# Scattering weighted expert rows with an add into the output, in a one-layer kernel with eight experts

## The chip, the cores and the metric

The kernel runs on one core of one Trainium2 chip. The metric is device time in microseconds (us) from the first to the last instruction of one execution, lower is better. The reference is a plain JAX function; the kernel computes the same output in float32, with matmuls split into pairs of float16 numbers.

## What is computed

One layer over x of 16 sequences x 512 tokens x 256 channels (8192 tokens). First a token mixer: normalised and modulated rows, three projections, a causal convolution of 4 taps, a gated recurrence over time, a projection back, a per-sequence gain `ga`, and the sum with x, called x1 here. Then a layer of 8 experts, of which each token uses two:

```python
h = _layernorm(x1) * (1 + cb) + sb
probs = softmax(logits(h)); rw, sel = top_k(probs, 2)      # per token
comb = sum(one_hot(sel, 8) * rw[..., None], axis=1)
h1 = gelu(einsum('nc,efc->enf', h, w1)); y = einsum('enf,ecf->enc', h1, w2)
out = x1 + gb * einsum('enc,ne->nc', y, comb)              # gb: one row of 256 per sequence
```

## The kernel before

It has four stages, each a block of programs for SyncE (SP, which issues most DMAs), GpSimd (POOL, which issues the indirect DMAs), ScalarE (ACT), VectorE (DVE) and TensorE (PE). Each engine runs its own program in order; semaphores join them. A helper `count` makes a semaphore with so many increments a round, and `.at(i)` is its value when round i is done.

1. *Setup* loads and splits weights.
2. *The mixer* (sequences b = 0 to 15, one step each, software pipelined: a step works on the sequences t+2 to t-2). x lies whole in the tile `X`, and POOL adds the mixer's result to it there (L561), so `X` becomes x1. The normalised rows for the experts are put into `h2`, the router picks two experts, and two tag columns go beside the 256 channels: the token's number and its first expert (L833, L834). POOL scatters the rows with 8 indirect DMAs a step into `sorted_x` in HBM, one region per expert (L539). Logits and top two are kept (L836, L837). The steps are a loop of two with a few unrolled at both ends.
3. *The experts* go over `sorted_x` in `BLOCKS` = 71 blocks of 256 rows. The end of a region is filled up from the tile `padding`, and 7 spare blocks are filled too (L510, L515); tables say from which row and for which expert each block is. The programs are steps i, with slot s = i % 2 for the buffers:
   - SP, step i: wait for `rows_t` and `tag_ok` of block i-2, read the row number, load block i into `xin[s]` (L1048 to L1053).
   - PE, step i: wait for the rows of block i+1 and transpose them (4 transposes, L1151); the hidden layer of block i (24 matmuls, L1164 to L1166); the output layer of block i-1 (24 matmuls, L1180 to L1182), at whose end it sets `y_ok`.
   - ACT, step i: high half of block i+1 (L1071), gelu of block i in two halves (L1077), and the copy of the finished block i-1 from PSUM into `yo` (L1083), which sets `y_sb`.
   - DVE, step i: low half of block i+1 (L1104), its tags (L1109), the split of the gelu of block i (L1120, L1124), and the row numbers `index` of block i (L1130), which waits for the scatter of block i-2 (`y_out`).
   - POOL, step i: two indirect DMAs that write the block into `expert_y`, which has one row for each token and choice (L1038).
4. *The combine stage*: for each sequence it loads 2 x 512 rows of `expert_y` and the gain row, scales (ACT, L1207), adds the second (DVE, L1218), multiplies by the gain (L1222), adds to `X` (POOL, L1235) and stores (SP, L1250).

Of the kernel before, what the change touches and what calls it, by code (L numbers as in the profile page):

```python
# [18 lines left out]
ALU = mybir.AluOpType  # L19
# [15 lines left out]
ROW = C + 2  # L35
# [6 lines left out]
ARENA = 15056  # L42
# [21 lines left out]
def build(nc, x, wi, wf, wg, conv_i, conv_f, conv_f_rows, gnorm, wo, gamma, beta, gate, w12, c_t, wmod, out):  # L64
    with ExitStack() as ctx:
# [16 lines left out]
        expert_y = nc.dram_tensor("expert_y", [2 * N + (E + SPARE) * BLK, C], F32, kind="Internal").ap()  # L82


        X = sb("X", [P, TILES, C])
# [23 lines left out]
        logits = sb("logits", [P, TILES, E])  # L109
        top = sb("top", [P, TILES, 2])  # L110
        tokens = sb("tokens", [P, J])
        scale_y = sb("scale_y", [P, M])
        prob = sb("prob", [P, 2, TILES])
# [23 lines left out]
        def flat(ap):  # L137
            return ap.rearrange("p a b -> p (a b)")

# [245 lines left out]
        dead_end = at[0]  # L385
# [12 lines left out]
        logit_b, top_b = place(at, [J, E]), place(at, [J, E])  # L398
        slots_f = place(at, [2 * J])
        slots_b = place(at, [2 * J], I32)  # L400
        assert at[0] <= KEPT_AT
        tp, prj = bank[0:2], bank[2:4]
# [11 lines left out]
        padding = place(at, [(E + SPARE) * SUB, ROW])  # L414
        after_padding = at[0]
        assert at[0] <= mixer_end
        spread = place(at, [TILES, E])
        ratio = place(at, [TILES])
        denom = place(at, [TILES])

        skipped, row, which_f = (place(at, [BLOCKS]) for _ in range(3))
# [5 lines left out]
        assert at[0] <= dead_end  # L427
# [5 lines left out]
        ga_in, cs_in, stage_in = count("ga_in", 16), count("cs_in", 16), count("stage_in", 16)  # L433
        stage_scaled, stage_lo = count("stage_scaled", 2), count("stage_lo", 1)
# [20 lines left out]
        kept, pick_f = count("kept", 2), count("pick_f", 2)  # L455
# [3 lines left out]
        tagged = count("tagged", 3)  # L459
        scattered = count("scattered", 16 * 2 * J)  # L460

        def steps(eng, step, ahead=2, behind=1):


            for t in range(-1, 2 * behind):
                step(t, t % 2)
            with eng.Fori(behind, (B - ahead) // 2) as half:
                for s in range(2):
                    step(2 * half + s, s)
            for t in range(B - ahead, B + 2):  # L470
                step(t, t % 2)

        def has(n):

            return not isinstance(n, int) or 0 <= n < B

        with nc.Block() as block:

            @block.sync
            def _(sp):  # L480
                def step(t, s):
                    n, a, b, c = t + 2, t + 1, t, t - 1
                    if has(t + 3):
                        x_in.wait(sp, n)
                        sp.dma_start(X[:, bass.ds((t + 3) * J, J), :],
                                     x[bass.ds((t + 3) * T, T), :].rearrange("(j p) c -> p j c", p=P)
                                     ).then_inc(x_in.sem, 16)
# [19 lines left out]
                steps(sp, step, ahead=4)  # L507
                sp.wait_ge(padding_ok, 2)

                sp.dma_start(sorted_x[E * REGION:E * REGION + SPARE * BLK, :].rearrange("(s p) c -> p s c", p=P),  # L510
                             padding[:, E * SUB:(E + SPARE) * SUB]).then_inc(padded, 16)
                sp.wait_ge(free_ok, 1)
                for e in range(E):
                    first = sp.value_load(free_i[0:1, e:e + 1], min_val=0, max_val=E * REGION - BLK)
                    sp.dma_start(sorted_x[bass.ds(first, BLK), :].rearrange("(s p) c -> p s c", p=P),  # L515
                                 padding[:, e * SUB:(e + 1) * SUB]).then_inc(padded, 16)
                sp.wait_ge(padded, 16 * (E + 1))

            @block.gpsimd
            def _(pool):  # L520
# [12 lines left out]
                def step(t, s):  # L533
# [17 lines left out]
                    if has(d):  # L551
                        slot_ok.wait(pool, d)
                        tagged.wait(pool, d)
                        settle()
                        scatter(h2[s], range(SOON))
                    if has(b):
# [3 lines left out]
                        xb = X[:, bass.ds(b * J, J), :]  # L560
# [23 lines left out]
            def _(act):  # L584
# [6 lines left out]
                def step(t, s):  # L591
                    n, a, b, c = t + 2, t + 1, t, t - 1

                    def normalise(j):

                        nc.scalar.activation(h2[1 - s][:, j, 0:C], flat(X[:, bass.ds(c * J + j, 1), :]), ACT.Identity,
# [57 lines left out]
                    if has(n):  # L654
# [4 lines left out]
                        for j in range(J):  # L659
                            nc.scalar.activation(xn[:, j], flat(X[:, bass.ds(n * J + j, 1), :]), ACT.Identity,  # L660
# [13 lines left out]
                    if has(a):  # L674
                        square(a, 0)
                        tanh(1)

                steps(act, step, behind=2)

            @block.vector  # L680
            def _(dve):
# [32 lines left out]
                def clear_padding(half):  # L714

                    x1_ok.wait(dve, B - 1)
                    tiles = (E + SPARE) * SUB // 2
                    nc.vector.memset(padding[:, half * tiles:(half + 1) * tiles], 0.0).then_inc(zeroed, 1)

                def step(t, s):  # L720
                    n, a, b, c, d = t + 2, t + 1, t, t - 1, t - 2
                    last_routed = isinstance(t, int) and t == B
                    if last_routed:
                        clear_padding(0)
# [56 lines left out]
                    if has(n):  # L781
                        statistics(n, lambda j: flat(X[:, bass.ds(n * J + j, 1), :]), x_in, bns1, stats1, mv1, moments1)
# [18 lines left out]
                    if has(b):  # L801
                        statistics(b, lambda j: flat(X[:, bass.ds(b * J + j, 1), :]), x1_ok, bns2, stats2, mv2, moments2)
                    if has(a):
                        recurrence(a, 0)
                    if last_routed:
                        clear_padding(1)
                    if has(c):
# [9 lines left out]
                        for j in range(J):  # L817
                            top_ok.wait(dve, c, j + 1)
                            settle()
                            nc.vector.max_index(picks[:, j], top_b[:, j], logit_b[:, j]).then_inc(picked.sem, 1)  # L820
                        picked.wait(dve, c)
# [14 lines left out]
                        nc.vector.tensor_copy(logits[:, bass.ds(c * J, J), :], logit_b).then_inc(kept.sem, 1)  # L836
                        nc.vector.tensor_copy(top[:, bass.ds(c * J, J), :], top_b[:, :, 0:2]).then_inc(kept.sem, 1)  # L837
# [5 lines left out]
                    if last_routed:  # L843

                        dve.wait_ge(zeroed, 2)
                        tagged.wait(dve, B - 1)
                        nc.vector.memset(padding[:, :, C + 1], -1.0).then_inc(padding_ok, 1)
                        nc.vector.tensor_scalar(padding[:, :, C], number[:, 0:(E + SPARE) * SUB], float(P), tokens[:, 0:1],
                                                ALU.mult, ALU.add).then_inc(padding_ok, 1)

                steps(dve, step, behind=2)
# [24 lines left out]
                nc.vector.tensor_copy(which, which_f[0:1]).then_inc(table_ok, 1)  # L876

# [102 lines left out]
        at = [0]  # L980
        xin = [place(at, [SUB, ROW]) for _ in range(2)]
        tag = [place(at, [2, SUB]) for _ in range(2)]
        second = [place(at, [SUB]) for _ in range(2)]
        index = [place(at, [SUB], I32) for _ in range(2)]
        xh = [place(at, [M, BLK], F16) for _ in range(2)]
# [5 lines left out]
        assert at[0] <= after_padding  # L991
# [3 lines left out]
        expert_dve = sem("expert_dve")  # L995
        spread_ok, exp_ok = sem("spread_ok"), sem("exp_ok")
        rows_in = [count(f"rows_in{s}", 16) for s in range(2)]
        y_out = [count(f"y_out{s}", 16 * SUB) for s in range(2)]
        tag_ok, second_ok, index_ok = count("tag_ok", 1, 2), count("second_ok", 1), count("index_ok", 1)
        rows_t = count("rows_t", 1, 2)  # L1000
# [4 lines left out]
        y_ok, y_sb = count("y_ok", 1, 2), count("y_sb", 1, 2)  # L1005
# [22 lines left out]
        with nc.Block() as block:  # L1028

            @block.gpsimd  # L1030
            def _(pool):
                def step(i, s, half):

                    pool.wait_ge(index_ok.sem, index_ok.at(i))
                    pool.wait_ge(y_sb.sem, y_sb.at(i))
                    pool.sem_inc(pool_settled, 1)
# [9 lines left out]
            def _(sp):  # L1046
                def step(i, s, half):
# [10 lines left out]
            def _(act):  # L1058
                act.sem_inc(x_hi.sem, 2)
                act.sem_inc(gelu_ok.sem, 4)  # L1060
                act.sem_inc(y_sb.sem, 2)
                act.wait_ge(spread_ok, 2)
                nc.scalar.activation(flat(spread), flat(spread), ACT.Exp).then_inc(exp_ok, 1)
                nc.scalar.activation(ratio, ratio, ACT.Exp).then_inc(exp_ok, 1)
                nc.scalar.preload_act_table(ACT.Gelu)

                def step(i, s, half):
# [11 lines left out]
                    if exists(i - 1):  # L1079
                        act.wait_ge(y_ok.sem, y_ok.at(i - 1))  # L1080
                        if reuses(i - 1):
                            act.wait_ge(y_out[1 - s].sem, y_out[1 - s].at(half - 2 + s))
# [3 lines left out]
                block_steps(act, step, -1, BLOCKS + 1)  # L1086

            @block.vector
            def _(dve):
# [4 lines left out]
                link = linker(dve, expert_dve)  # L1094

                nc.vector.tensor_tensor(spread, logits[:], top[:, :, 0:1].to_broadcast([P, TILES, E]),
                                        ALU.subtract).then_inc(spread_ok, 1)
# [201 lines left out]
```

## Time and profile before

| | |
|---|---|
| runs | 1117.10, 1114.80, 1116.48 us (median 1116.48) |
| span of the profiled execution | 1117.3 us; no other time of that execution is listed, the nearest run is 1117.1 |
| PE, DVE, ACT, POOL busy | 78%, 72%, 42%, 45% of the span |
| granted TensorE clock, mean | 0.863 of full speed |
| DMA | 112.18 MB, 100 GB/s over the span |

A share over the whole span says little, since the stages have different limits; it has to be read stage by stage. A granted clock of 1.00 is 2.4 GHz, 0.50 is 1.2 GHz.

### The profile page before, as it was taken

How to read it: one execution, taken by the hardware profiler on the slowest of the kernel's cores; microseconds unless marked ns; L12 is line 12 of the kernel's file. 1: busy time of each engine (PE TensorE's matmuls, PEld its weight loads, DVE VectorE, ACT ScalarE, POOL GpSimd, SP SyncE). 2: the span in 40 equal slices, each digit the busy share in tenths (PEclk: the TensorE clock that was granted, in tenths of full speed). 3: DMA queues.
4: the chain of work that ended last, by engine and by line, in shares of the span. 5: the costliest groups of instructions: out<-in, count | busy, mean ns of one | idle time of the engine just before them, and what ended most of it. 6: DMA issues, size and time to landing. Idle time of an engine off the chain costs nothing. (4 is left out here: it accounts for less than half of the span.)

```text
span 1117.3 us, 23737 instructions
## 1 busy us (share of the span) xinstructions
PE 866.8 (78%) x6272; PEld 652.3 (58%) x6273; DVE 804.8 (72%) x2046; ACT 466.6 (42%) x826; POOL 504.5 (45%) x460
## 2 busy tenths in 40 slices
PE   4789898788898888798421999999999999994000
PEld 2356455555455555455310888889888888993000
DVE  4578999989999899998652555555555555552997
ACT  2456555455445455444211343344443343341432
POOL 1024765556665556675752233333333333332454
PEclk9788988888998888998755999999999999998555
DMA  4211122222212222211226333333333333323996
GB/s 133 83 53 53 39 81 86 76 80 89 66 61 76 75 85 85 71 38 57 85 83 164 87 94 94 94 91 87 92 93 94 90 94 94 94 85 99 348 347 220
DMA packets 82349, 112.18 MB, mean 100 GB/s; under 512 B 9280, under 2 KB 69184, under 8 KB 82320
## 3 DMA queue, kind: packets, MB, share of 16 engines
q1 hardware_dynamic: 69360, 76.31, 24.0%
q0 software_dynamic: 12960, 35.54, 8.8%
q8 instruction: 11, 0.18, 0.1%
q14 instruction: 18, 0.15, 0.0%
HBM read 63.88 MB, written 47.94 MB: 100 GB/s over the span
## 5 line engine op out<-in xcount | busy, mean ns | idle before, releaser
L1038 POOL DMA_INDIRECT expert_y<-arena x142 | 140.1, 987 | 282.0 <-ACT arena L1083 241.6
L539 POOL DMA_INDIRECT sorted_x<-arena x128 | 130.3, 1018 | 63.2 <-issue 35.4
L1165 PE MATMUL bank<-arena,WEH 128*128 128x256 f16 x568 | 155.4, 274 | 0.0
L1164 PE MATMUL bank<-arena,WEH 128*128 128x256 f16 x568 | 155.4, 274 | 0.0
L1166 PE MATMUL bank<-arena,WEL 128*128 128x256 f16 x568 | 155.3, 273 | 0.0
L1180 PE MATMUL bank<-WEH,arena 128*128 x568 | 155.0, 273 | 0.0
L1182 PE MATMUL bank<-WEH,arena 128*128 x568 | 154.8, 273 | 0.0
L1181 PE MATMUL bank<-WEL,arena 128*128 x568 | 154.8, 273 | 0.0
L1077 ACT ACTIVATE arena<-bank 128x512 f32<-128x512 f32 x142 | 84.8, 597 | 93.1 <-PE bank L1166 93.1
L1120 DVE TENSOR_SCALAR arena<-arena 128x512 f16<-128x512 f32 x142 | 60.6, 427 | 73.6 <-ACT arena L1077 69.6
L1083 ACT ACTIVATE arena<-bank 128x512 f32<-128x512 f32 x71 | 42.4, 597 | 150.1 <-PE bank L1182 150.1
L916 PE MATMUL bank<-ones,arena 128*128 128x1 f32 x256 | 52.7, 336 | 61.1 <-ACT arena L589 61.1
L883 PE MATMUL bank<-arena,WFH 128*128 128x512 f16 x256 | 97.2, 380 | 0.3 <-DVE arena L778 0.3
L884 PE MATMUL bank<-arena,WFH 128*128 128x512 f16 x256 | 96.9, 378 | 0.0
L885 PE MATMUL bank<-arena,WFL 128*128 128x512 f16 x256 | 96.8, 378 | 0.0
L791 DVE SCALAR_TENSOR_TENSOR arena<-arena,conv 128x512 f32<-128x512 f32 x96 | 88.9, 988 | 6.2 <-ACT arena L647 6.2
L1124 DVE SCALAR_TENSOR_TENSOR arena<-arena 128x512 f16<-128x512 f32 x142 | 91.3, 684 | 0.0
L916 PEld LDWEIGHTS bank<-ones,arena 128*128 128x128 f32 x256 | 51.4, 307 | 64.7 <-ACT arena L589 51.9
L1104 DVE SCALAR_TENSOR_TENSOR arena<-bank,arena 128x512 f16<-128x512 f32 x71 | 49.1, 691 | 36.6 <-ACT arena L1071 36.5
L544 POOL TENSOR_TENSOR arena<-arena,minus_half 128x4 f32<-128x4 f32 x16 | 17.5, 1095 | 121.7 <-DVE arena L739 121.7
L1218 DVE SCALAR_TENSOR_TENSOR arena<-arena,prob 128x256 f32<-128x256 f32 x64 | 58.1, 967 | 17.1 <-ACT arena L1207 17.1
L1151 PE MATMUL bank<-ident,arena 128*128 128x128 f32 x284 | 43.6, 277 | 29.3 <-DMA arena<-sorted_x 29.3
(179 smaller groups left out, 2110.3 us busy)
## 6 DMA issues: line engine op xcount, KB each, us to landing
arena<-sorted_x SPq DMA_DIRECT2D x71, 258.0 KB, 3.0
arena<-expert_y SPq DMA_DIRECT2D x32, 512.0 KB, 5.7
X<-in_x SPq DMA_DIRECT2D x16, 512.0 KB, 5.0
arena<-in_w SPq DMA_DIRECT2D x16, 512.0 KB, 3.4
out_x<-X SPq DMA_DIRECT2D x16, 512.0 KB, 4.2
arena<-mod_rows SPq DMA_DIRECT2D x32, 128.0 KB, 4.9
arena<-mod_rows SPq DMA_DIRECT2D x16, 256.0 KB, 4.5
expert_y<-arena POOLq DMA_INDIRECT x142, 2.4
```

Source lines behind the costliest of these rows:

```text
L539: pool.indirect_dma_start(sorted_x, bass.IndirectOffsetOnAxis(ap=slots_b[:, i:i + 1], axis=0), buffer[:, i % J], None).then_inc(scattered. ...
L883: nc.tensor.matmul(dst, wh, hh[:, k, first:first + T], start=i == 0, stop=False)
L884: nc.tensor.matmul(dst, wh, hl[:, k, first:first + T], start=False, stop=False)
L885: last = nc.tensor.matmul(dst, wl, hh[:, k, first:first + T], start=False, stop=i == len(ways) - 1)
L916: last = nc.tensor.matmul(ssq[:, j:j + 1], sq[:, m, j * P:(j + 1) * P], ones[:, 0:1], start=m == 0, stop=m == M - 1)
L1038: pool.indirect_dma_start(expert_y, bass.IndirectOffsetOnAxis(ap=index[s][:, t:t + 1], axis=0), yo[s][:, t], None).then_inc(y_out[s].sem, 16)
L1164: nc.tensor.matmul(dst, WEH[:, cols], xh[s][:, m], start=m == 0, stop=False)
L1165: nc.tensor.matmul(dst, WEH[:, cols], xl[s][:, m], start=False, stop=False)
L1166: last = nc.tensor.matmul(dst, WEL[:, cols], xh[s][:, m], start=False, stop=m == M - 1)
L1180: nc.tensor.matmul(dst, gh[r][:, f, tok], WEH[:, cols], start=f == 0, stop=False)
L1181: nc.tensor.matmul(dst, gh[r][:, f, tok], WEL[:, cols], start=False, stop=False)
L1182: last = nc.tensor.matmul(dst, gl[r][:, f, tok], WEH[:, cols], start=False, stop=f == FC - 1)
```

## The change

The combine stage is taken out. The mixer stores x1 into the output itself. A row in `sorted_x` grows from 258 to 516 words: 256 channels, 4 tags (token, first expert, and the two probabilities, now computed in the mixer), and the gain row of its sequence, which SP loads into `h2` with 4 DMAs a step. In the expert stage DVE, not ACT, takes the result out of PSUM and multiplies it by the row's weight and the gain row, and POOL scatters it with an add into the output. A scatter waits until all blocks of the experts before have landed. The mixer's steps are all written out, and x lives in a ring of 6 sequences. The padding tile shrinks to one block of 256 rows, which is written 15 times.

```diff
@@ SP, mixer
+                    if has(c):
+                        x1_ok.wait(sp, c)
+                        sp.dma_start(out[c * T:(c + 1) * T, :].rearrange("(j p) c -> p j c", p=P), x_slot(c)
+                                     ).then_inc(x1_out[c % 2].sem, 16)
+                        scattered.wait(sp, c - 2)
+                        for j in range(J):
+                            sp.dma_start(h2[c % 2][:, j, GAIN:ROW], mod_rows[c:c + 1, 3 * C:4 * C].to_broadcast([P, C])
+                                         ).then_inc(gain_in[c % 2].sem, 16)
...
+                for n in range(SPARE):
+                    sp.dma_start(sorted_x[E * REGION + n * BLK:E * REGION + (n + 1) * BLK, :].rearrange(
+                        "(s p) c -> p s c", p=P), padding).then_inc(padded, 16)
@@ DVE, mixer: nine operations for the probabilities in place of the two copies into logits and top
+                nc.vector.tensor_tensor(below, top_b, top_b[:, :, 0:1].to_broadcast([P, J, E]), ALU.subtract)
...
+                nc.vector.tensor_scalar(folded, folded, -S2, S2, ALU.mult, ALU.add).then_inc(folded_ok.sem, 1)
+                nc.vector.reciprocal(inverse, folded).then_inc(inverse_ok.sem, 1)
+                nc.vector.tensor_reduce(inverses, inverse, AX.X, ALU.add).then_inc(inverses_ok.sem, 1)
...
@@ SP, expert stage, step i
-                    sp.dma_start(xin[s], sorted_x[bass.ds(first, BLK), :].rearrange("(s p) c -> p s c", p=P)
+                    sp.dma_start(xin[s], sorted_x[bass.ds(first, BLK), 0:GAIN].rearrange("(s p) c -> p s c", p=P)
                                  ).then_inc(rows_in[s].sem, 16)
+                    sp.wait_ge(y_sb.sem, y_sb.at(i - 2))
+                    sp.dma_start(gain[s], sorted_x[bass.ds(first, BLK), GAIN:ROW].rearrange("(s p) c -> p s c", p=P)
+                                 ).then_inc(gains_in[s].sem, 16)
@@ ACT, expert stage
-                        nc.scalar.activation(flat(yo[1 - s]), y_bank[1 - s][:], ACT.Copy,
-                                             scale=1 / S2).then_inc(y_sb.sem, 1)
@@ DVE, expert stage, the end of step i
+                    if exists(i - 1):
+                        r = 1 - s
+                        dve.wait_ge(weight_ok.sem, weight_ok.at(i - 1))
+                        dve.wait_ge(y_ok.sem, y_ok.at(i - 1))
+                        dve.wait_ge(gains_in[r].sem, gains_in[r].at(half - 1 + s))
+                        if reuses(i - 1):
+                            dve.wait_ge(y_out[r].sem, y_out[r].at(half - 2 + s))
+                        for t in range(SUB):
+                            nc.vector.scalar_tensor_tensor(yo[r][:, t], y_bank[r][:, t * C:(t + 1) * C],
+                                                           weight[r][:, t:t + 1], gain[r][:, t], ALU.mult,
+                                                           ALU.mult).then_inc(y_sb.sem, 1)
@@ POOL, expert stage
+                    if reuses(i):
+                        landed = [pool.value_load(added[r][0:1, bass.ds(i, 1)], min_val=16 * SUB,
+                                                  max_val=16 * SUB * BLOCKS) for r in range(2)]
+                        for r in range(2):
+                            pool.wait_ge(y_out[r].sem, landed[r])
...
-                        pool.indirect_dma_start(expert_y, bass.IndirectOffsetOnAxis(ap=index[s][:, t:t + 1], axis=0),
-                                                yo[s][:, t], None).then_inc(y_out[s].sem, 16)
+                        pool.indirect_dma_start(out, bass.IndirectOffsetOnAxis(ap=index[s][:, t:t + 1], axis=0),
+                                                yo[s][:, t], None, compute_op=ALU.add).then_inc(y_out[s].sem, 16)
```

## Rows read from the trace of the kernel before

**Rows 1.** Windows: us; busy (instructions) of PE, PEld, DVE, ACT, POOL; clock; DMA share; GB/s

```profile
0.00:553.00 553.00, 453.79 (x2528) 283.20 (x2529) 474.74 (x1299) 270.58 (x468) 300.09 (x275) 0.87 0.23 74
553.00:608.00 55.00, 6.62 (x52) 5.96 (x52) 24.21 (x95) 3.49 (x7) 26.77 (x28) 0.50 0.43 121
608.00:1018.00 410.00, 406.37 (x3692) 363.16 (x3692) 229.29 (x573) 164.70 (x287) 137.23 (x139) 0.99 0.32 90
1026.00:1117.30 91.30, 0.00 (x0) 0.00 (x0) 76.58 (x80) 27.27 (x64) 37.53 (x16) 0.50 0.91 299
```

**Rows 2.** Timeline, one block of the expert stage: start, us, engine, line, operation

```profile
801.83 0.16 DVE L1109 COPY arena<-arena 128x4 f32<-128x4 f32 x1
802.89 0.38 SPq L1052 DMA_DIRECT2D arena<-sorted_x  x1
...
805.38 0.27 PE L1182 MATMUL bank<-WEH,arena 128*128 x1
805.49 0.60 PE L1151 MATMUL bank<-ident,arena 128*128 128x128 f32 x4
805.78 0.60 ACT L1083 ACTIVATE arena<-bank 128x512 f32<-128x512 f32 x1 [2.11 <-PE bank L1182]
...
811.18 0.60 PE L1151 MATMUL bank<-ident,arena 128*128 128x128 f32 x4
```

**Rows 3.** The row loads of the expert stage (line L1052), issue to landing

```profile
DMA to landing us min/median/max: 2.7/3.0/3.3
```

**Rows 4.** Timeline, mixer: the float32 operation on a 128x256 PSUM tile

```profile
349.01 1.66 DVE L778 SCALAR_TENSOR_TENSOR arena<-bank,arena 128x256 f32<-128x256 f32 x4
```

**Rows 5.** Timeline: what SP does between a wait's end and an issue, and between issues

```profile
582.11 0.25 DVE L848 TENSOR_SCALAR arena<-number,tokens 128x30 f32<-128x30 f32 x1
582.39 0.40 SPq L510 DMA_DIRECT2D sorted_x<-arena  x1
...
589.95 9.23 SPq L515 DMA_DIRECT2D sorted_x<-arena  x8
```

**Rows 6.** PE alone in a mixer step by windows; a wait, 60 to 550 us

```profile
369.00:371.00 2.00, 0.00 (x0) 0.88 0.14 25
371.00:373.00 2.00, 0.41 (x2) 0.50 0.96 294
...
380.00:381.00 1.00, 1.00 (x8) 0.62 0.00 0
```

```profile
PE bank L916 <- ACT arena L589: 60.0, 15, 4.7
```

**Rows 7.** PE where the expert stage begins: first transposes, and windows

```profile
611.21 1.11 PE L1151 MATMUL bank<-ident,arena 128*128 128x128 f32 x4 [28.87 <-DMA arena<-sorted_x]
```

```profile
616.00:617.00 1.00, 1.00 (x9) 0.86 0.67 206
617.00:618.00 1.00, 1.00 (x12) 1.00 0.66 120
```

**Rows 8.** The scatters of the expert stage: timeline, and issue to landing

```profile
801.51 0.96 POOL L1038 DMA_INDIRECT expert_y<-arena  x1 [3.37 <-ACT arena L1083]
802.78 0.96 POOL L1038 DMA_INDIRECT expert_y<-arena  x1 [0.30 <-issue]
```

```profile
DMA to landing us min/median/max: 2.4/2.4/3.7
```

**Rows 9.** Timeline of a mixer step: dependent small operations, and L705 beside POOL

```profile
348.43 0.22 DVE L768 TENSOR_REDUCE arena<-arena 128x8 f32<-128x64 f32 x1
348.78 0.17 DVE L771 CAST arena<-arena 128x8 int32<-128x8 f32 x1
...
367.45 2.70 DVE L705 SCALAR_TENSOR_TENSOR arena<-arena 128x512 f32<-128x512 f32 x1 [0.44 <-issue]
...
367.57 2.02 POOL L577 TENSOR_TENSOR WEL<-arena,WEH 128x1024 f32 x1
```

**Rows 10.** Padding between mixer and experts: its DMA issues (KB each, us to landing)

```profile
sorted_x<-arena SPq DMA_DIRECT2D x8, 258.0 KB, 5.1
...
sorted_x<-arena SPq DMA_DIRECT2D x1, 1806.0 KB, 8.5
```

More of the change, by code:

```diff
@@ L398, in build @@
         logit_b, top_b = place(at, [J, E]), place(at, [J, E])
+        below, folded, inverse = (place(at, [J, E]) for _ in range(3))
+        inverses, partition, first_p, second_p = (place(at, [J]) for _ in range(4))
         slots_f = place(at, [2 * J])
@@ L412, in build @@
         at = [0]
-        padding = place(at, [(E + SPARE) * SUB, ROW])
+        padding = place(at, [SUB, ROW])
         after_padding = at[0]
         assert at[0] <= mixer_end
[L417 to L421, printed above, removed]
+        at = [mixer_arena_end]
+        skipped, row, which_f, first, spare, done = (place(at, [BLOCKS]) for _ in range(6))
         reached, jumps = place(at, [BLOCKS, E]), place(at, [BLOCKS, E])
@@ L426, in build @@
         from_row, which = (place(at, [BLOCKS], I32)[0:1] for _ in range(2))
-        assert at[0] <= dead_end
+        added = [place(at, [BLOCKS], I32) for _ in range(2)]
+        assert at[0] <= KEPT_AT
         table_dve, table_ok, padding_ok, padded = map(sem, ("table_dve", "table_ok", "padding_ok", "padded"))
@@ L458, in build, with steps @@
         own_rank, slot_f, slot_ok = count("own_rank", 2), count("slot_f", 1), count("slot_ok", 1)
-        tagged = count("tagged", 3)
+        tagged = count("tagged", 5)
         scattered = count("scattered", 16 * 2 * J)
[L462 to L470, printed above, removed]
+        def steps(eng, step):
+            for t in range(-1, B + 2):
                 step(t, t % 2)
         def has(n):
-            return not isinstance(n, int) or 0 <= n < B
+            return 0 <= n < B
         with nc.Block() as block:
@@ L503, in step @@
                                      ).then_inc(cs_in.sem, 16)
+                    if has(c):
[6 more added lines that the diff above has]
+                                         ).then_inc(gain_in[c % 2].sem, 16)
                 sp.dma_start(X[:, J:2 * J, :], x[T:2 * T, :].rearrange("(j p) c -> p j c", p=P)
                              ).then_inc(x_in.sem, 16)
-                steps(sp, step, ahead=4)
+                steps(sp, step)
                 sp.wait_ge(padding_ok, 2)
-                sp.dma_start(sorted_x[E * REGION:E * REGION + SPARE * BLK, :].rearrange("(s p) c -> p s c", p=P),
-                             padding[:, E * SUB:(E + SPARE) * SUB]).then_inc(padded, 16)
+                sp.dma_start(out[N:N + BLK, :].rearrange("(s p) c -> p s c", p=P), padding[:, :, GAIN:ROW]
+                             ).then_inc(padded, 16)
+                for n in range(SPARE):
+                    sp.dma_start(sorted_x[E * REGION + n * BLK:E * REGION + (n + 1) * BLK, :].rearrange(
+                        "(s p) c -> p s c", p=P), padding).then_inc(padded, 16)
                 sp.wait_ge(free_ok, 1)
                 for e in range(E):
[L514 to L517, printed above, removed]
+                    begin = sp.value_load(free_i[0:1, e:e + 1], min_val=0, max_val=E * REGION - BLK)
+                    sp.dma_start(sorted_x[bass.ds(begin, BLK), :].rearrange("(s p) c -> p s c", p=P), padding
+                                 ).then_inc(padded, 16)
+                sp.wait_ge(padded, 16 * (1 + SPARE + E))
+                for s in range(2):
+                    x1_out[s].wait(sp, B // 2 - 1)
             @block.gpsimd
@@ L553, in step @@
                         tagged.wait(pool, d)
+                        gain_in[s].wait(pool, d // 2)
                         settle()
@@ L676, in step @@
                         tanh(1)
-                steps(act, step, behind=2)
+                    if has(c):
+                        below_ok.wait(act, c)
+                        nc.scalar.activation(flat(folded), flat(below), ACT.Tanh, scale=0.5).then_inc(folded_ok.sem, 1)
+                steps(act, step)
             @block.vector
@@ L820, in step @@
                             nc.vector.max_index(picks[:, j], top_b[:, j], logit_b[:, j]).then_inc(picked.sem, 1)
+                        folded_ok.wait(dve, c - 1, 1)
+                        top_ok.wait(dve, c)
+                        nc.vector.tensor_tensor(below, top_b, top_b[:, :, 0:1].to_broadcast([P, J, E]),
+                                                ALU.subtract).then_inc(below_ok.sem, 1)
                         picked.wait(dve, c)
@@ L843, in step @@
                     if last_routed:
-                        dve.wait_ge(zeroed, 2)
+                        dve.wait_ge(zeroed, 1)
                         tagged.wait(dve, B - 1)
                         nc.vector.memset(padding[:, :, C + 1], -1.0).then_inc(padding_ok, 1)
-                        nc.vector.tensor_scalar(padding[:, :, C], number[:, 0:(E + SPARE) * SUB], float(P), tokens[:, 0:1],
-                                                ALU.mult, ALU.add).then_inc(padding_ok, 1)
-                steps(dve, step, behind=2)
+                        nc.vector.tensor_copy(padding[:, :, C], tokens[:, 0:SUB]).then_inc(padding_ok, 1)
+                steps(dve, step)
                 table_link = linker(dve, table_dve)
@@ L876, in _ @@
                 nc.vector.tensor_copy(which, which_f[0:1]).then_inc(table_ok, 1)
+                table_link(nc.vector.tensor_tensor(jumps, reached, nblk.unsqueeze(1).to_broadcast([P, BLOCKS, E]),
+                                                   ALU.mult))
+                table_link(nc.vector.tensor_reduce(first, jumps, AX.X, ALU.add))
+                table_link(nc.vector.tensor_tensor(spare, number[:], first, ALU.subtract))
+                table_link(nc.vector.tensor_tensor(spare, spare, reached[:, :, E - 1], ALU.mult))
+                table_link(nc.vector.tensor_tensor(done, first, spare, ALU.add))
+                for s in range(2):
+                    table_link(nc.vector.tensor_scalar(added[s], done, float(1 - s), None, ALU.add))
+                    table_link(nc.vector.tensor_scalar(added[s], added[s], 1, None, ALU.arith_shift_right))
+                    table_link(nc.vector.tensor_scalar(added[s], added[s], 16.0 * SUB, 16.0 * SUB, ALU.mult, ALU.max))
             @block.tensor
@@ L977, in _ @@
                 steps(pe, step)
[L980 to L983, printed above, removed]
+        at = [after_padding]
+        xin = [place(at, [SUB, GAIN]) for _ in range(2)]
+        gain = [place(at, [SUB, C]) for _ in range(2)]
+        tag = [place(at, [TAG, SUB]) for _ in range(2)]
         index = [place(at, [SUB], I32) for _ in range(2)]
+        weight = [place(at, [SUB]) for _ in range(2)]
         xh = [place(at, [M, BLK], F16) for _ in range(2)]
@@ L1004, in build @@
         g_hi, g_lo = count("g_hi", 2, 2), count("g_lo", 2, 2)
-        y_ok, y_sb = count("y_ok", 1, 2), count("y_sb", 1, 2)
+        y_ok, y_sb = count("y_ok", 1, 2), count("y_sb", 2, 2)
         def block_steps(eng, step, first=0, end=BLOCKS):
@@ L1078, in step @@
                                                  scale=1 / S2).then_inc(gelu_ok.sem, 1)
[L1079 to L1082, printed above, removed]
-                        nc.scalar.activation(flat(yo[1 - s]), y_bank[1 - s][:], ACT.Copy,
-                                             scale=1 / S2).then_inc(y_sb.sem, 1)
-                block_steps(act, step, -1, BLOCKS + 1)
+                block_steps(act, step, -1)
             @block.vector
@@ L1113, in step @@
                         dve.wait_ge(tag_ok.sem, tag_ok.at(i))
-                        nc.vector.tensor_scalar(second[s], tag[s][:, 1], which_f[:, bass.ds(i, 1)], float(N),
-                                                ALU.not_equal, ALU.mult).then_inc(second_ok.sem, 1)
+                        if reuses(i):
+                            dve.wait_ge(y_out[s].sem, y_out[s].at(half - 1))
+                        nc.vector.tensor_copy(index[s], tag[s][:, 0]).then_inc(index_ok.sem, 1)
+                        dve.wait_ge(y_sb.sem, y_sb.at(i - 2))
+                        nc.vector.scalar_tensor_tensor(weight[s], tag[s][:, 1], which_f[:, bass.ds(i, 1)], tag[s][:, 3],
+                                                       ALU.not_equal, ALU.mult).then_inc(second_ok.sem, 1)
                         for n in range(2):
```

182 lines of the change are left out of this document (68 added, 114 removed).

## The prediction, written before the changed kernel ran

> **What bounds the kernel now.** I began with the busy time by stage [rows 1]. The mixer takes 553 us, the padding and tables after it 55, the expert stage 410, and the combine stage 91.3; the 8 us left are the last scatters. In the expert stage PE is busy 406.4 of 410 us at a clock of 0.99: PE bounds it. The combine stage has no matmul; DVE is busy 76.6 of its 91.3 us.
>
> Next the timeline of one block [rows 2]. The transposes L1151 start at 805.49 and again at 811.18: 5.69 us of PE work a block. ACT's copy L1083, which needs the last matmul of a block (805.38), starts at 805.78, while PE is already in the next block's transposes. To be seen: nothing waits for that copy but the scatter.
>
> Then the row loads. The load issued at 802.89 is released by the tags of a block (L1109, 801.83) and is for the transposes of 811.18, 8.29 us later. It lands in 3.0 us [rows 3]. So it has 5.3 us to spare, and the steady state never waits for it.
>
> **The change part by part: the new wait on SP.** In step i SP now loads the rows of block i, then waits for `y_sb` of block i-2, then loads the gains of block i. What is queued behind that wait is SP's step i+1, with the rows of block i+1. `y_sb` of block i-2 is set at the end of DVE's step i-1, after `y_ok`, the last thing that PE does in its step i-1. And PE's step i begins with the transposes of block i+1. So PE cannot begin a step until a load has landed that was issued after its step before was over. This is a closed ring, walked once a block: output layer, weighting on DVE, SP's wait and two issues, landing, transposes, hidden layer, output layer. The double buffers do not open it, since SP works through one program.
>
> What it adds to PE's 5.69 us, term by term:
> - From the moment PE would go on to DVE's start: 0.25, from ACT's 0.29 (805.49 to 805.78) [rows 2]. I take it that DVE is through with its splits by then, as it is now (the output layer of the block before gives it time).
> - Two operations on 128x256 out of PSUM. L778 takes 1.66 for four [rows 4], so 0.83 for two; with the end of the second I take 0.9.
> - SP from the semaphore to the gains' issue: 0.03 where a wait alone lay between (L848 ends 582.36, L510 at 582.39) [rows 5], 0.90 where a value had to be loaded from SBUF too (L1109 ends 801.99, L1052 at 802.89) [rows 2]. The gains' address uses the value already loaded: 0.2, near the first.
> - From the gains' issue to that of the rows, which needs such a value: L515 does just this, 8 issues in 9.23 us, or (9.23 - 0.38)/7 = 1.26 each [rows 5].
> - Landing: 2.7 to 3.3 alone [rows 3]. The 256 KB of gains, issued 1.26 us before, take 0.88 us at the 299 GB/s of the combine stage [rows 1], so they are mostly gone. I take 3.1; the upper bound is 3.0 + 0.88 = 3.9.
>
> Sum: 0.25 + 0.9 + 0.2 + 1.26 + 3.1 = 5.7 us a block. The same from the other side: the issue moves from 802.89 to 811.18 + 0.25 + 0.9 + 0.2 + 1.26 = 813.79, 10.9 us later, of which 5.3 were spare. Bounds: 5.1 (with 0.83, 0.03 and 2.7) and 7.2 (with 0.9 for SP and 3.9). The ring is walked for the rows of blocks 3 to 70, 68 times: 388 us.
>
> **The clock.** PE now idles about 5.5 us in each block. In the mixer it idles 60.0 us in 15 waits at L916, 4.0 us each. In the step of these rows the clock drops inside that idle time, between 369 and 371, and comes back at 380.76 (0.62 in the window to 381); the first matmul was at 372.6 (busy 0.41 in the window to 373), 8.2 us before [rows 6]. Nearer is the beginning of the expert stage, with the same matmuls: transposes from 611.21, the clock back at 616.28 (0.86 in the window to 617), 5.1 us later [rows 7]. Work at half clock takes twice as long and so loses half of that time: 2.5 us a block, 170 us in 68. Bounds: nothing if the clock stays up; 4.1 us by the mixer's row; 5.69 if all of a block's work is at half clock.
>
> The Trainium skill speaks against this change here (TensorE: Matmul & The Clock Gate, "HAM oscillation — how this bites in real kernels"): a kernel that waits for a DMA at each tile falls back to the half rate and starts every tile cold. The trace agrees as far as it goes, with 0.50 after the waits of 4 us at L916. By this page the loss comes back in every block, as in my sum; without it the sum would be that of the first rival.
>
> **The scatter with an add.** No row shows an accumulating DMA. DVE waits for the scatter of block i-2 before it splits block i. Counted from the end of the weighting (the first tile is 0.45 earlier), the plain scatter lands at -0.45 + 0.8 + 0.96 + 0.3 + 0.96 + 2.4 = 5.0 us (0.8: a copy starting at 800.11 like L1083 ends at 800.71, POOL starts at 801.51) [rows 8]. The output layer ends at 0.2 + 1.26 + 3.1 + 5.69 + 2.5 = 12.8, and all of DVE's work for a block is 229.3/71 = 3.2 us [rows 1]. So the landing may take 7.0 us instead of 2.4 before it costs; the longest plain one took 3.7. I take nothing; the cover is the long ring itself, and without it each us more is 68 us. POOL's waits for the experts before are covered likewise.
>
> **The mixer.** DVE gets nine small operations, most of them dependent on the one before, for two copies. Dependent ones start 0.35 apart (L768, L771) [rows 9]: six links are 2.1 us. But behind them DVE stands anyway: L705 takes 2.70 us there, until just after POOL's L577 ends at 369.59 [rows 9], so what is put ahead of it is partly free. Bounds 0 and 2.1 us a step; I take 0.6, 10 us in 16 steps (up to 34). The written-out steps may save the 0.44 us before L705 once in a while; that is in it. ACT's new Tanh waits for DVE's first new operation; behind it is the next step's first silu, and ACT is busy only 270.6 of 553 us [rows 1]: nothing. SP's five more DMAs a step stand at its step's end, with the next load of x behind them, and POOL's scatter, with the add of x1 behind it, waits for the gains. They have about half a step of 553/16 = 35 us, and the longest landing of a DMA here is 8.5 us [rows 10]: nothing, but up to 8.5 us a step if that cover were gone.
>
> **Between the stages.** Padding grows from 1806 + 8 x 258 = 3870 KB [rows 10] to 256 + 15 x 516 = 7996 KB. At 299 GB/s [rows 1] the 4.2 MB more are 14 us; part of it lies beside POOL's last scatters, and the smaller memsets give some back. I take +10, bounds 0 and 20.
>
> **The combine stage goes:** -91.
>
> **Sum.** 1117.3 + 388 + 170 + 10 + 10 - 91 = 1604 us. The median of the runs is 0.8 below that span, so 1604 stands.
>
> **Rivals.**
> - *The clock stays up* in spite of the gaps: 1604 - 170 = 1434 us. Against it, the waits at L916 are shorter than mine and the clock fell. Chance 0.08.
> - *The clock comes back later*: by the mixer's row 68 x 1.6 = 109 more, 1713; if never within a block, 68 x 3.2 = 217 more, 1821. For it speaks that row, against it that its first matmuls have one column. Chance 0.09.
> - *The add is slow*: landing in 10 us, 68 x 3 = 204 more, 1808. Chance 0.03.
> - *Faster, because SP's wait is covered.* The place is the same wait: if the next rows landed before PE needs them, the stage would keep its 5.69 us a block, and the time would be 1117.3 + 20 - 91 = 1046. This decides below (91 - 20)/68 = 1.04 us of delay a block; the landing alone is 2.7. Chance 0.02.
>
> My own forecast has 0.78. Its own range is 1540 to 1700: the gap's bounds are -41 and +102, the mixer's and the padding's together -20 and +34, and a clock back half a us earlier or later is 17. The range given is 1530 to 1705 and leaves out most of the rivals. Chances: faster by over 0.2% (about what a measurement of this kernel can tell from no change) 0.02, the same 0.01, slower 0.97.
>
> **What would show it.** An expert stage of some 968 us with the transposes 13.9 us apart; PE idle 5.5 us before the transposes of each block, released by the rows' DMA; SP released by DVE's weighting, with gains and rows issued 1.3 us apart; the clock half down in each block; DVE, ACT and POOL far from busy there; the mixer near 563 us. I would be wrong if the rows of a block were issued before the weighting of the block three ahead of it, or if the clock stayed at 1.00 across the gaps.

## The result: 47% slower, and the profile after

| | median | runs | ratio to before, 95% |
|---|---|---|---|
| before | 1116.32 us | 1114.80 to 1117.10 | |
| the change | 1645.09 us | 1644.79 to 1653.93 | 1.4748 [1.4710, 1.4786] |

1604 us was forecast, with a range of 1530 to 1705. The profiled execution has a span of 1643.7 us.

By stage, in windows of the changed kernel with the columns of [rows 1]:

```profile
0.00:569.00 569.00, 451.88 (x2528) 283.24 (x2529) 483.96 (x1398) 274.15 (x482) 302.91 (x279) 0.85 0.41 124
569.00:635.00 66.00, 6.62 (x52) 5.96 (x52) 27.03 (x118) 5.01 (x9) 25.31 (x25) 0.50 0.70 237
635.00:1644.00 1009.00, 558.48 (x3692) 428.64 (x3692) 281.21 (x781) 127.05 (x213) 221.44 (x142) 0.74 0.29 55
```

The 410 us of the expert stage and the 99 us behind it have become 1009 us, in which no engine is busy for more than 56% of the time (PE), at a clock of 0.74 instead of 0.99; the DMA engines are busy for 29% of it. PE has the same 3692 instructions as in [rows 1], but their busy time went from 406 to 558 us, which is the mark of a slower clock. A stage in which every engine is idle for 44% of the time or more, and the DMA engines too, points to a ring of waits.

The four longest waits of the changed kernel in total (engine, waiting line, releaser: us, times, longest), and then SP's own:

```profile
POOL out_x L1110 <- DVE arena L1203: 757.1, 68, 36.7
ACT arena L1142 <- PE bank L1222: 654.3, 70, 10.1
DVE arena L1165 <- ACT arena L1142: 515.6, 70, 25.5
PE bank L1222 <- DMA arena<-sorted_x: 470.0, 70, 35.9
```

```profile
SPq L1127 <- DVE arena L1203: 828.4, 69, 13.8
```

Each engine waits for the next one once a block. Read as a circle: SP's gain load (L1127) waits for DVE's weighting (L1203), PE's transposes (L1222) wait for the rows from SP, ACT for PE, DVE for ACT, and the weighting for the last matmul of PE's output layer. Before, SP waited for the tags and PE for no DMA in the steady state.

One turn, in the timeline of the changed kernel:

```profile
1099.02 0.27 PE L1253 MATMUL bank<-WEH,arena 128*128 x1
```

```profile
1099.80 0.48 DVE L1203 SCALAR_TENSOR_TENSOR arena<-bank,arena 128x256 f32<-128x256 f32 x1
1100.55 0.37 SPq L1127 DMA_DIRECT2D arena<-sorted_x  x1
1100.69 1.56 POOL L1110 DMA_INDIRECT out_x<-arena  x1 [10.18 <-DVE arena L1203]
1101.90 0.38 SPq L1124 DMA_DIRECT2D arena<-sorted_x  x1
1102.55 1.56 POOL L1110 DMA_INDIRECT out_x<-arena  x1 [0.30 <-issue]
1105.91 1.11 PE L1222 MATMUL bank<-ident,arena 128*128 128x128 f32 x4 [6.61 <-DMA arena<-sorted_x]
...
1119.35 1.11 PE L1222 MATMUL bank<-ident,arena 128*128 128x128 f32 x4 [6.07 <-DMA arena<-sorted_x]
```

These answer to [rows 2]. The last matmul of a block starts at 1099.02; then come the weighting (the line shows its second half), the gains' issue, the rows' issue, the landing, and the transposes at 1105.91. The next transposes are at 1119.35, 13.44 us on; over 68 blocks the mean is 14.24, against 5.69 before.

The granted clock over one turn (windows of PE alone):

```profile
1101.00:1103.00 2.00, 0.00 (x0) 0.75 0.67 136
1103.00:1105.00 2.00, 0.00 (x0) 0.50 1.00 174
...
1107.00:1109.00 2.00, 2.00 (x12) 0.54 0.00 0
1109.00:1111.00 2.00, 2.00 (x21) 1.00 0.00 0
```

It falls in the idle stretch and is back some 3 us after the transposes of 1105.91. 12 matmuls start in the window of 0.54, and 21 in the next: the count alone shows the two levels. Over 67 blocks, by the trace's clock records, the clock is at 0.50 for 4.0 us of a block's work in the mean (2.8 to 6.3), the work being counted from the start of the transposes to that of the last matmul.

### The profile page after: what moved, and what is told of

Its sections match the earlier page's. It is cut to its first block and busy times, and to the rows that moved or that the text cites. A ratio compares the mean times of both kernels' runs of the same rounds, so it can differ in the third digit from the quotient of the medians.

```text
span 1643.7 us, 23721 instructions
## 1 busy us (share of the span) xinstructions
PE 1017.0 (62%) x6272; PEld 717.8 (44%) x6273; DVE 792.2 (48%) x2296; ACT 406.2 (25%) x704; POOL 549.7 (33%) x445
## 5 line engine op out<-in xcount | busy, mean ns | idle before, releaser
L1110 POOL DMA_INDIRECT out_x<-arena x142 | 221.4, 1559 | 804.2 <-DVE arena L1203 757.1
L1222 PE MATMUL bank<-ident,arena 128*128 128x128 f32 x284 | 78.5, 431 | 470.0 <-DMA arena<-sorted_x 470.0
L1222 PEld LDWEIGHTS bank<-ident,arena 128*128 128x128 f32 x284 | 50.5, 215 | 489.4 <-DMA arena<-sorted_x 265.5
L1142 ACT ACTIVATE arena<-bank 128x512 f16<-128x512 f32 x71 | 42.4, 597 | 654.3 <-PE bank L1222 654.3
L1235 PE MATMUL bank<-arena,WEH 128*128 128x256 f16 x568 | 202.4, 356 | 0.2 <-issue 0.2
L1236 PE MATMUL bank<-arena,WEH 128*128 128x256 f16 x568 | 201.7, 355 | 0.0
L1237 PE MATMUL bank<-arena,WEL 128*128 128x256 f16 x568 | 198.5, 350 | 0.0
L1148 ACT ACTIVATE arena<-bank 128x512 f32<-128x512 f32 x142 | 84.8, 597 | 207.5 <-PE bank L1237 207.5
L1235 PEld LDWEIGHTS bank<-arena,WEH 128*128 x568 | 71.9, 127 | 45.5 <-issue 24.1
```

The lines of the kernel that those rows point to most:

```text
L1110: pool.indirect_dma_start(out, bass.IndirectOffsetOnAxis(ap=index[s][:, t:t + 1], axis=0), yo[s][:, t], None, compute_op=ALU.add).then_inc ...
L1222: last = nc.tensor.transpose(xt_bank[1 - s][:, m * BLK + t * P:m * BLK + (t + 1) * P], xin[1 - s][:, t, m * P:(m + 1) * P], ident[:])
L1235: nc.tensor.matmul(dst, WEH[:, cols], xh[s][:, m], start=m == 0, stop=False)
L1236: nc.tensor.matmul(dst, WEH[:, cols], xl[s][:, m], start=False, stop=False)
L1237: last = nc.tensor.matmul(dst, WEL[:, cols], xh[s][:, m], start=False, stop=m == M - 1)
```

## Experiments

Each kernel was timed against the kernel before on the same chip; the ratios have 95% intervals. Means over blocks are of each run's trace.

### e2: the wait alone, in the kernel before

```diff
                     sp.wait_ge(tag_ok.sem, tag_ok.at(i - 2))
+                    if not isinstance(i, int) or i >= 3:
+                        sp.wait_ge(y_sb.sem, y_sb.at(i - 3))
                     first = sp.value_load(from_row[0:1, bass.ds(i, 1)], min_val=0,
```

> The kernel before with one wait more on SP: the rows of block i are loaded only after the copy of block i-3 out of PSUM (y_sb). Nothing else of the change is in it. Ring theory: per block 0.3 from PE to ACT, 0.6 copy, 0.9 to the issue, 3.0 landing = 4.8 us more, and 2.0 to 3.2 for the clock: 1117 + 68 x 6.8 to 8.0 = 1580 to 1660 us. If the wait is harmless by itself (rival: it takes DVE's weighting, the gain loads or the add): under 1150.

1641.27 us, ratio 1.4684 [1.4646, 1.4722]. No add, no weighting on DVE, no gain rows, no change in the mixer, the combine stage still there: one wait makes the kernel before as slow as the changed one, within the range expected for the ring. It is sufficient. That the two times agree so closely is chance: this ring is shorter (13.3 us a block in the mean over 68, against 14.24), and the combine stage is still paid for. One turn of 13.47 us (timeline of e2, transposes and the load that they wait for):

```profile
1104.62 1.11 PE L1153 MATMUL bank<-ident,arena 128*128 128x128 f32 x4 [4.80 <-DMA arena<-sorted_x]
...
1118.09 1.12 PE L1153 MATMUL bank<-ident,arena 128*128 128x128 f32 x4 [4.65 <-DMA arena<-sorted_x]
```

PE idles 4.7 us before the transposes in the mean, against 6.4 in the changed kernel, which is 1.6 less, but the turn is only 0.95 shorter. The rest is in the work, 8.3 us against 7.6: the clock falls later, and 5.4 us of a block's work are at 0.50 instead of 4.0.

### e1: only SP's order changed

```diff
+                    if exists(i - 2):
-                    sp.wait_ge(y_sb.sem, y_sb.at(i - 2))
-                    sp.dma_start(gain[s], sorted_x[bass.ds(first, BLK), GAIN:ROW]...
+                        sp.wait_ge(y_sb.sem, y_sb.at(i - 4))
+                        first = row_of(i - 2)
+                        sp.dma_start(gain[s], sorted_x[bass.ds(first, BLK), GAIN:ROW]...
...
-                block_steps(sp, step)
+                block_steps(sp, step, 0, BLOCKS + 2)
```

> The changed kernel with one edit on SP: in step i it loads the rows of block i and then the gains of block i-2 (waiting for the weighting of block i-4), so that no row load stands behind the weighting of the block before. Theory A (SP's order is the whole cause): each block falls from 14.2 us to PE's 5.7, and the time to 1645 - 69 x 8.5 = 1060 us, faster than before. Theory B (under it lies a second ring: DVE waits for the scatter-add of block i-2 before it splits block i, which takes some 6 us to land after the weighting, then 2.6 us of splits and 0.9 of weighting): 9.6 to 10.5 us a block, 1330 to 1390 us. Theory C (the order on SP matters little, the weighting on DVE and the add are what costs): over 1550. I expect B.

1364.81 us, ratio 1.2199 [1.2178, 1.2219]: theory B. SP's order costs 280 us in the changed kernel, and under it lies a second ring, which the first one had covered. DVE's timeline in e1:

```profile
1002.25 0.17 DVE L1184 CAST arena<-arena 128x2 int32<-128x2 f32 x1 [6.28 <-DMA out_x<-arena]
1002.48 0.22 DVE L1186 SCALAR_TENSOR_TENSOR arena<-arena 128x2 f32<-128x2 f32 x1
1002.70 0.76 DVE L1192 TENSOR_SCALAR arena<-arena 128x512 f16<-128x512 f32 x2
1003.38 1.28 DVE L1196 SCALAR_TENSOR_TENSOR arena<-arena 128x512 f16<-128x512 f32 x2
1004.58 0.15 DVE L1200 TENSOR_TENSOR arena<-arena 128x2 f32<-128x2 f32 x1
1004.65 0.87 DVE L1209 SCALAR_TENSOR_TENSOR arena<-bank,arena 128x256 f32<-128x256 f32 x2
...
1012.39 0.17 DVE L1184 CAST arena<-arena 128x2 int32<-128x2 f32 x1 [6.20 <-DMA out_x<-arena]
```

From one row-number cast (L1184) to the next it is 10.14 us: 3.27 of DVE to the end of the weighting (L1209), and 6.87 until the scatter-add of that block has landed, for which the cast waits. The change had moved this little operation from behind the splits (L1130, before) to in front of them, and all of DVE's block stands behind it.

### e6: e1 without the add

```diff
-                                                yo[s][:, t], None, compute_op=ALU.add).then_inc(y_out[s].sem, 16)
+                                                yo[s][:, t], None).then_inc(y_out[s].sem, 16)
```

> The kernel of e1 with plain scatters; it leaves out the add. In e1 a block is 10.15 us: 6.9 from the end of the weighting to the landing of the scatter-add, and 3.25 of DVE behind it. A plain scatter takes 2 x 0.6 us less on POOL and 0.6 to 1.6 less to land: 8.0 to 8.6 us a block, 1365 - 69 x 1.8 = 1240 us (1215 to 1260). If the add is free there: 1365.

1250.34 us, ratio 1.1173 [1.1151, 1.1196]. The mean turn is 8.35 us instead of e1's 9.93: in the second ring the add costs 1.6 us a block, 108 of the 114 us. The rest lies behind the last block.

### e3: the changed kernel without the add

The same edit on the changed kernel.

> The changed kernel with the expert scatters as plain writes; it leaves out the add (the output holds the last weighted row only). Ring theory: the scatter is not in the ring, so 1625 to 1650 us, at most the landing of the rows a few tenths shorter. Rival (the add sets the pace or slows the row loads): at least 3% faster, under 1595.

1631.40 us, ratio 1.4571 [1.4546, 1.4595]: 1% less than with the add. Where the first ring sets the pace, the same edit that gives 114 us in e6 gives 14, and the time from the last matmul of a block to the next transposes is 6.65 us in e3 as in the changed kernel. The add's landing (first fence: the changed kernel; second: e3) is slower, but covered:

```profile
DMA to landing us min/median/max: 3.6/4.0/5.3
```

```profile
DMA to landing us min/median/max: 2.4/3.4/4.0
```

### e4: PE kept busy in the gap

```diff
                     if exists(i + 1):
-                        pe.wait_ge(rows_in[1 - s].sem, rows_in[1 - s].at(half + s))
                         pe.wait_ge(x_lo.sem, x_lo.at(i - 1))
+                        for _ in range(45):
+                            nc.tensor.matmul(xt_bank[1 - s][:, 0:BLK], WEH[:, 0:P], WEH[:, 0:BLK],
+                                             start=True, stop=True)
+                        pe.wait_ge(rows_in[1 - s].sem, rows_in[1 - s].at(half + s))
```

> The changed kernel with 45 matmuls (128x256, into the PSUM bank that the transposes overwrite next) in front of PE's wait for the rows in each block, 4.9 us of work inside the 6.5 us gap. Theory: the clock stays at 1.00, a block falls from 14.24 to 6.53 + 5.69 = 12.2 us, the time to 1645 - 69 x 2.0 = 1505 us. Rival (the clock costs nothing, as PE's work is not what the ring waits for): no change or slower.

1608.38 us, ratio 1.4371 [1.4347, 1.4394]. The sign is as expected, the size is not: 37 us instead of 140. The clock was not at 1.00 throughout, as I had expected, but at 0.96 (windows of PE from 700 to 1500 us; first the changed kernel, then e4):

```profile
700.00:1500.00 800.00, 444.06 (x2927) 0.74 0.30 55
```

```profile
700.00:1500.00 800.00, 684.95 (x5742) 0.96 0.32 58
```

And with the clock at 1.00 a block's work is still longer than before. In this block of e4 every window around it is at 1.00 (two of them stand below it):

```profile
1111.85 0.66 PE L1224 MATMUL bank<-ident,arena 128*128 128x128 f32 x4 [1.28 <-DMA arena<-sorted_x]
1112.89 0.28 PE L1237 MATMUL bank<-arena,WEH 128*128 128x256 f16 x1 [0.38 <-issue]
...
1118.24 0.27 PE L1255 MATMUL bank<-WEH,arena 128*128 x1
```

```profile
1112.00:1114.00 2.00, 1.62 (x15) 1.00 0.18 28
...
1116.00:1118.00 2.00, 2.00 (x21) 1.00 0.00 0
```

From the transposes to the first hidden matmul it is 1.04 us, against 0.44 before (805.49 to 805.93), and to the last matmul 6.39 against 5.58 (5.69 less one matmul's 0.11) [rows 2]. In 47 of 68 blocks of e4 the clock is at 1.00 throughout, and this work takes 6.5 us in the mean; in the other 21 it falls for 3.4 us of the work, which takes 7.9.

PE reads its expert number with a value load in front of each group. In e4's trace PE's sequencer begins this load (L1229) at 1111.96, when the transposes are already under way, and the hidden matmul starts at 1112.89. Before, the same load (L1156) begins at 809.80, 1.4 us ahead of the transposes of 811.18, so it is over when the matmuls need it. That fits the 0.6 us (1.04 less 0.44); no run moved the load to test it.

So of the 2.0 us that a block's work is longer in the changed kernel, 0.9 are there at full clock too, and some 1.1 come with the clock. The two are not a plain sum: at half clock the transposes alone take 1.11 us, and the load hides behind them.

That explains the miss. The mean turn of e4 is 13.55 us, not 12.2, with 6.65 us from the last matmul to the transposes as before. The sum left out 0.9 for the restart, and 0.4 for the blocks in which the clock still fell. The saving of 0.7 us in 68 turns is 47 us, of which 10 are lost at the start of the stage, where the filler stands too.

### e5: both rings opened

e1, with the cast moved to the end of DVE's step:

```diff
@@ DVE, expert stage, before the splits of block i
-                        if reuses(i):
-                            dve.wait_ge(y_out[s].sem, y_out[s].at(half - 1))
-                        nc.vector.tensor_copy(index[s], tag[s][:, 0]).then_inc(index_ok.sem, 1)
@@ after the weighting of block i-1
+                    if exists(i):
+                        if reuses(i):
+                            dve.wait_ge(y_out[s].sem, y_out[s].at(half - 1))
+                        nc.vector.tensor_copy(index[s], tag[s][:, 0]).then_inc(index_ok.sem, 1)
```

> The kernel of e1 with one more edit on DVE: the row numbers (index) of block i, with the wait for the scatter-add of block i-2, move from in front of the splits to the end of the step, behind the weighting of block i-1. Two-ring theory: both rings are open, a block falls from e1's 10.15 us to 5.8 to 6.2, which is 1365 - 69 x 4.1 = 1080 us (1065 to 1110), faster than the kernel before. Rival (POOL is next: two gathers of 1.56 us, 0.3 between, two value loads of 0.9 and 0.4 to begin make 5.6, and the landing grows): 7 us a block or more, 1145 us and up. Rival (e1's wait was not what set its pace): over 1300.

1066.04 us, ratio 0.9522 [0.9504, 0.9540]: 4.8% faster than before, with the add, the weighting on DVE and no combine stage. The mean turn is 5.70 us. The expert stage is bound by PE again (e5, window of 200 us):

```profile
700.00:900.00 200.00, 200.00 (x1834) 180.76 (x1833) 140.25 (x390) 63.30 (x106) 114.97 (x71) 1.00 0.72 139
```

### e7: the mixer's new chain moved

```diff
@@ DVE, mixer
-                        probabilities(c, h2[1 - s])
...
+                    if has(d):
+                        probabilities(d, h2[s])
                     if has(b):
                         ssq_ok.wait(dve, b)
```

> The kernel of e5 with the chain of eight small operations for the probabilities moved, in the mixer, from the end of DVE's step (where it adds to the step, and one of them waits 1.8 us for POOL) into the next step, ahead of DVE's wait for the sum of squares, in which DVE idles 1.8 us. If the mixer's 14 us more come from that chain: e5 less 5 to 14 us. Rival (they come from the DMAs or the written-out code): no change against e5.

1051.75 us, ratio 0.9407 [0.9390, 0.9424], 14.3 us less than e5. At the old place one operation on four elements a partition lasts until POOL's L599, a subtraction, is over (changed kernel, mixer):

```profile
341.31 0.18 DVE L749 TENSOR_REDUCE arena<-arena 128x4 f32<-128x32 f32 x1
341.65 1.84 DVE L752 TENSOR_SCALAR arena<-arena 128x4 f32<-128x4 f32 x1
343.63 0.18 DVE L756 RECIPROCAL arena<-arena 128x4 f32<-128x4 f32 x1
```

```profile
341.43 2.02 POOL L599 TENSOR_TENSOR WEL<-arena,WEH 128x1024 f16<-128x1024 f32 x1
```

L752 ends with L599, at 343.5; then four more small ones of the chain stand in front of the long recurrence. L752 takes 1.83 us in the median of the 16 steps. At the new place it takes 0.17 in every one:

```profile
341.46 0.17 DVE L752 TENSOR_SCALAR arena<-arena 128x4 f32<-128x4 f32 x1
```

### e9: the spare padding written early

On top of e7, the tile is filled before the mixer's steps, and SP writes the spare blocks in steps 2 to 8:

```diff
...
+                    if 2 <= t < 2 + SPARE:
+                        n = t - 2
+                        sp.dma_start(sorted_x[E * REGION + n * BLK:E * REGION + (n + 1) * BLK, :].rearrange(
+                            "(s p) c -> p s c", p=P), padding).then_inc(padded, 16)
...
```

> The kernel of e7 with the padding tile filled at the mixer's start, and with the padding of the output's end and of the seven spare blocks (256 + 7 x 516 KB) written during the mixer's steps 2 to 8 in place of after the mixer; the padding of the eight regions' ends stays where it is. If the stretch between mixer and experts is 10 us longer than before because of the bytes of padding: 1052 - 6 to 11, so 1041 to 1046 us. If it is POOL's last scatters or the tables that hold it: 1052.

1041.98 us, ratio 0.9308 [0.9290, 0.9325]. This is the fastest version, 6.9% under the kernel before and 37% under the changed one.

## Why the prediction was right

**The ring: right, and its price 13% low.** The forecast said 5.7 us over PE's own work, 68 times. Measured, as means over 68 blocks of the timeline, from the start of the last matmul of a block: 0.46 to DVE's start (0.36 forecast: 0.11 + 0.25), 1.10 to the gains' issue (1.1), 1.55 to the rows' issue (1.26), 3.54 to the transposes (3.1). That is 6.65, less the 0.11 that PE would have taken anyway 6.5 us, inside the bounds of 5.1 to 7.2. Two terms were short. From the gains' issue to the rows' it took 1.2 to 1.85, and that term had no bounds of its own. And the rows land later beside the gains: issue to landing is 3.4 us in the median, against 3.0 in e2, which has no gains, while without the add it is still 3.3 (e3). e2 shows that the wait suffices, e1 that 280 us go with it, and e5 that the stage is PE's again once the second ring is open too.

**The clock: direction right, size right by luck.** Forecast 2.5 us a block, all of it the clock; measured 2.0 (from the transposes to the last matmul 7.60 us instead of 5.58). By e4 only some 1.1 of them come with the clock; 0.9 is PE starting again after a stop, which the sum did not have. [rows 7] could not show it: the transposes there are at half clock and take 1.11 us, behind which a value load does not show. The clock also came back after 4.0 us of work in the mean, not 5.1.

**The scatter with an add: nothing, right.** It had up to 7.0 us to land, and its median landing is 4.0; e3 gives 1%. But the sentence that the cover is the long ring itself was the important one: with that cover gone (e1) the same wait sets the pace, and e6 prices the add at 1.6 us a block. I saw the wait, and not that it would be the next ring.

**The mixer: 10 forecast, 14.3 measured** (the end of POOL's last L577 or L599 went from 561.8 to 576.0). The place was right, the reason half. The chain was to be free where DVE is held up by POOL anyway; but it reaches into that stretch, L752 is held up in place of the recurrence, and the rest of the chain runs only after POOL is through. The Trainium skill has the rule (SBUF — State Buffer, "SBUF: two separate sides"): VectorE in a mode that reads through both ports and GpSimd take the shared pair exclusively, for a whole instruction. The trace agrees as far as the times go, 1.84 us for four elements beside L599 and 0.17 without it; the mode of L752 is shown by no run. e7 is 14.3 us faster than e5, and its last L599 ends at 563.9 instead of 579.0, some 2 later than L577 before.

**Between the stages: 10 forecast.** The first transposes went from 611.21 to 635.17, 24.0 us, of which 14.3 are the mixer's: 9.7 are left. e9 writes 3.9 of the 8 MB earlier and is 9.8 us faster than e7; the stretch from the last L599 (L601 there) to the first transposes falls from 57.3 to 48.9 us.

**The sum.** From the first transposes to the end it was 506.1 us before and is 1008.5 now, 502.4 more. The ring gives 68 x (14.24 - 5.69) = 581, the combine stage -91, which makes 490. The other 12 are mostly in the tail: 33 us pass between the last transposes (1610.80) and the end, against 21.7 before from the last transposes (1004.34) to the combine stage (1026), with waits for scatter-adds that no ring covers (6.1 at DVE's cast, 3.0 at POOL). 14.3 + 9.7 + 502.4 = 526.4, the difference of the spans. The forecast was 487; 23 of the 39 missing are the blocks, 12 the tail, 4 the mixer.

**The rivals.** That the clock stays up is refuted (0.74). That it comes back later than after 5.1 us of work is refuted for the mean (4.0), though in 12 of 67 blocks it was 5.8 to 6.3. The slow add did not decide in this kernel, and does in e1. The faster rival was wrong for the kernel as written. Its figure of 1046 us is near what e7 and e9 gave (1052 and 1042), but by luck: with both waits off the path and nothing else changed (e5) it is 1066, since the first transposes and the tail cost more than its 20 us.

## What to carry to other kernels

Before a wait is added to a queue, name the next instruction of that queue and who needs it: a DMA queue in program order turns "this buffer must be free" into "everything behind it must wait", and double buffers do not help. When a ring is found, look for the next one under it before pricing the repair, since covered waits do not show in the waits view: DVE's wait for the scatter-add is there once, with 6.1 us, in the changed kernel. And an idle PE cost more than its idle time here, 2.0 us a block through the clock and its restart.

## What the runs showed of the hardware that was not expected

- The indirect DMA with an add holds POOL for 1.56 us, the plain one for 0.96 [rows 8]. Counted from its start it lands in 4.0 us (median) in the changed kernel and in 3.4 without the add (e3), in 4.3 in e1 and 3.7 in e6: in the median the add is later by just the 0.6 us that POOL is held longer. The 2.4 us of [rows 8] is a plain one of another kernel, with other transfers beside it.
- e2's gap is 1.6 us shorter than that of the changed kernel, but its turn is only 0.95 us shorter. The other 0.7 were paid back in work at half clock. So the price of a gap is not proportional to it here.
- After a stop PE needed 0.6 us more to its first hidden matmul than in an unbroken stream, at full clock too (e4: 1.04 us against 0.44).
- SP's issue that needs a value from SBUF came 1.2 to 1.85 us after the issue before it, against 1.26 in [rows 5].
